# Leaving out a queue's repeated waits in a decoder layer with cross-attention and a mixture of experts

**Profile.** One profiled execution on the slowest core, in us unless ns is written; L12 is line 12 of the kernel. 1 busy time (PEld: TensorE's weight loads), 2 busy tenths in 40 slices (PEclk: granted clock), 3 DMA queues, 4 the chain that ended last, 5 costly groups with the idle time before them and its releaser, 6 DMA issues.

```text
span 281.6 us, 8739 instructions; the slowest of 8 cores (279.9 to 281.6 us)
## 1 busy us (share of the span) xinstructions
PE 259.8 (92%) x2747; PEld 150.7 (54%) x2747; DVE 224.1 (80%) x466; ACT 202.6 (72%) x312; POOL 116.8 (41%) x199
## 2 busy tenths in 40 slices
PE   7799987989899899999999999999999899989994
PEld 3656444433334435544344363354432789989993
DVE  1789575599679999888998988989876386798885
ACT  3477744857468578888989868789999577886730
POOL 8048253525105712201002877658885056321332
PEclk9799999999799999999999999999999999999999
DMA  6924240042502688300000222303110040004001
GB/s 137 315 96 115 66 90 0 3 107 53 129 3 58 104 172 167 84 2 2 2 2 2 74 78 81 111 2 107 47 40 0 17 136 3 0 2 152 3 0 40
DMA packets 12779, 18.35 MB, mean 65 GB/s; under 512 B 2992, under 2 KB 6976, under 8 KB 12736
## 3 DMA queue, kind: packets, MB, share of 16 engines
q1 hardware_dynamic: 12592, 17.63, 24.6%
q10 hardware_dynamic: 144, 0.16, 0.3%
HBM read 15.05 MB, written 2.74 MB: 63 GB/s over the span
## 4 chain that ended last, share of the span: by engine, by line
PE 78%; DVE 8%; issue 8%; ACT 3%; POOL 1%; DVEq 1%; POOLq 0%; ACTq 0%
PE ps L693 21%; PE ps L734 13%; PE ps L634 9%; DVE m_raw_c L1199 3%; PE ps L750 3%; PE ps L831 3%; PE ps L823 2%; PE ps L915 2%; PE ps L900 2%; PE ps L917 2%; PE ps L902 2%; PE ps L916 2%; PE ps L901 2%; PE ps L853 2%; PE ps L615 1%
## 5 line engine op out<-in xcount | busy, mean ns | idle before, releaser
L1032 ACT ACTIVATE pt<-ps 128x1024 f32<-128x1024 f32 (+2 forms) x122 | 115.8, 982 | 22.0 <-PE ps L634 9.2
L1199 DVE TENSOR_REDUCE m_raw_c<-ps 128x1 f32<-128x512 f32 x192 | 120.4, 684 | 12.3 <-PE ps L734 10.5
L693 PE MATMUL ps<-pt,vc 128*9 128x256 f32 (+1 forms) x832 | 62.3, 387 | 1.2 <-DVE m_raw_c L1199 0.4
L734 PE MATMUL ps<-kx,qx 64*128 64x512 bf16 x192 | 57.0, 380 | 2.5 <-DVE m_raw_c L1199 0.7
L634 PE MATMUL ps<-qx,kx 64*128 64x256 bf16 (+1 forms) x416 | 45.8, 271 | 1.5 <-ACT pt L1032 0.9
L734 PEld LDWEIGHTS ps<-kx,qx 64*128 64x128 bf16 x192 | 16.4, 93 | 35.5 <-issue 32.8
L1421 POOL TENSOR_TENSOR m_top<-mx,one 128x8 bf16<-128x8 f32 (+1 forms) x18 | 3.6, 200 | 71.3 <-DVE mx L1220 56.5
L634 PEld LDWEIGHTS ps<-qx,kx 64*128 64x128 bf16 (+1 forms) x416 | 19.6, 94 | 19.1 <-issue 15.4
L693 PEld LDWEIGHTS ps<-pt,vc 128*9 128x9 f32 (+1 forms) x832 | 15.6, 89 | 24.2 <-issue 18.8
L961 ACT ACTIVATE ht<-ps,wc 128x256 f32<-128x256 f32 x64 | 25.8, 473 | 2.9 <-PE ps L902 2.3
L1370 POOL TENSOR_TENSOR w_lo<-stage,w_hi 128x512 fp32r<-128x512 f32 x16 | 20.4, 1272 | 2.6 <-DVE m_raw_c L1199 0.4
(11 more groups left out here) (184 smaller groups left out, 447.4 us busy)
## 6 DMA issues: line engine op xcount, KB each, us to landing
stage<-in_w SPq DMA_DIRECT2D x16, 256.0 KB, 2.7
kx<-ck_scr SPq DMA_DIRECT2D x16, 150.1 KB
ck_scr<-k_part SPq DMA_DIRECT2D x18, 128.0 KB, 3.5
comb_rows<-comb_scr SPq DMA_DIRECT2D x8, 256.0 KB, 4.4
kx<-ck_scr SPq DMA_DIRECT2D x16, 100.1 KB
ctx_t<-in_ctx SPq DMA_DIRECT2D x6, 256.0 KB, 6.8
kx<-ck_scr SPq DMA_DIRECT2D x16, 50.0 KB
rows<-in_rows SPq DMA_DIRECT2D x1, 512.0 KB, 7.0
```

Source lines behind the costliest of these rows:

```text
L693: last = mm(o_ps[at:at + VC, q0:S], v[0:r, kt, g * HPG + 2 * j + hd, :], p[0:r, hd, k * nq:(k + 1) * nq], start=(tiles[0] == 0), stop=(kt ...
L734: last = mm(bank(op), qx[b][own, 2 * g + j, qt * P:(qt + 1) * P], kx[b][own, 2 * g + j, c * BANK:(c + 1) * BANK], start=True, stop=True)
L1032: av(pt[k % PT][0:r, :, 0:w], slot_banks(n)[0:r, :, 0:w], ACT.Exp, scale=SCALE).then_inc(exped, 1)
L1199: rmax(raw[:, c:c + 1], bank(op), AX.X).then_inc(emptied(op), 1)
```

**Starting point.**

| what | value |
|---|---|
| median of 3 runs | 284.05 us (283.37 to 284.2) |
| span of the profiled execution, slowest core | 281.6 us (cores: 279.9 to 281.6) |
| PE busy | 259.8 us, 92% |
| DVE busy | 224.1 us, 80% |
| ACT busy | 202.6 us, 72% |
| POOL busy | 116.8 us, 41% |
| mean granted TensorE clock, core by core | 0.988 to 1.000 |

**Task.**

```python
B, S, SE, D, H, FF, E, K = (16, 256, 1601, 128, 16, 512, 8, 2)   # B: 2 on each core; HD = D // H = 8

def _attn(q_in, k_in, v_in, wq, bq, wk, bk, wv, bv, wo, bo, causal):
    Q, Kp, V = ...                       # projections, reshaped to (B, S, H, HD)
    scores = jnp.einsum('bqhd,bkhd->bhqk', Q, Kp) / jnp.sqrt(jnp.float32(HD))
    if causal:
        scores = jnp.where(mask, scores, -jnp.inf)
    a = jax.nn.softmax(scores, axis=-1)
    return jnp.einsum('bhqk,bkhd->bqhd', a, V).reshape(Bq, Sq, Dm) @ wo + bo

def _moe(x, rw, rb, w1, b1, w2, b2):
    topw, topi = jax.lax.top_k(jax.nn.softmax(xf @ rw + rb, axis=-1), K)
    combine = ...                        # softmax of the two best, scattered to E columns
    h = jax.nn.gelu(jnp.einsum('td,edf->etf', xf, w1) + b1[:, None, :], approximate=False)
    eo = jnp.einsum('etf,efd->etd', h, w2) + b2[:, None, :]
    return jnp.einsum('etd,te->td', eo, combine)

x = _layernorm(x + _attn(x, x, x, ..., True), ln1_g, ln1_b)
x = _layernorm(x + _attn(x, encoder_output, encoder_output, ..., False), ln2_g, ln2_b)
x = _layernorm(x + _moe(x, router_w, router_b, e_w1, e_b1, e_w2, e_b2), ln3_g, ln3_b)
```

**Patch.** A small class stands between the program and four engines' queues (PE, ACT, DVE, POOL). It keeps, by semaphore, the highest number that this queue has waited for, and emits a wait only for a higher one. As counters only grow, an omitted wait would have passed at once. Nothing else of the program changes: the other waits stay instructions of their own, the operations and their order stay, and SyncE's queue is as it was. The other lines of the diff only take ScalarE's first DMA ahead of the wrapper and give instructions short names.

```diff
+class Queue:
+    def __init__(self, eng):
+        self.eng, self.seen = eng, {}
+
+    def wait_ge(self, s, n):
+        if self.seen.get(s.name, 0) >= n:
+            return
+        self.seen[s.name] = n
+        self.eng.wait_ge(s, n)
...
         @block.tensor
         def _(pe):
+            pe = Queue(pe)
...
         @block.scalar
         def _(act):
+            act.dma_start(wc[:, 0:WC_FIRST], a["wc"][:, 0:WC_FIRST]).then_inc(w_first, 16)
+            act = Queue(act)
             av, cp = nc.scalar.activation, nc.scalar.copy
-            act.dma_start(wc[:, 0:WC_FIRST], a["wc"][:, 0:WC_FIRST]).then_inc(w_first, 16)
...
         @block.vector
         def _(dve):
+            dve = Queue(dve)
...
         @block.gpsimd
         def _(pool):
+            pool = Queue(pool)
```

More of the change, by code:

```diff
@@ L1068, in _ @@
         def _(dve):
+            dve = Queue(dve)
             tt, ts, cp = nc.vector.tensor_tensor, nc.vector.tensor_scalar, nc.vector.tensor_copy
-            stt, rmax = nc.vector.scalar_tensor_tensor, nc.vector.reduce_max
-            nc.vector.memset(zeros[:].bitcast(F32), 0.0).then_inc(zeros_made, 1)
+            stt, rmax, rsum_of = nc.vector.scalar_tensor_tensor, nc.vector.reduce_max, nc.vector.reduce_sum
+            reduce, recip, memset = nc.vector.tensor_reduce, nc.vector.reciprocal, nc.vector.memset
+            bn_stats, bn_aggr = nc.vector.bn_stats, nc.vector.bn_aggr
+            memset(zeros[:].bitcast(F32), 0.0).then_inc(zeros_made, 1)
             def set_up(b):
-                nc.vector.memset(vs[b][:, :, :, HD], 1.0).then_inc(vs_made, 1)
-                nc.vector.memset(vc[b][:, :, :, HD], 1.0).then_inc(vc_made, 1)
+                memset(vs[b][:, :, :, HD], 1.0).then_inc(vs_made, 1)
+                memset(vc[b][:, :, :, HD], 1.0).then_inc(vc_made, 1)
             for b in range(B):
@@ L1148, in stats @@
                 for qt in range(QT):
-                    nc.vector.bn_stats(bst[z][:, b, qt, :], v[:, qt, :]).then_inc(y_stat[z], 1)
+                    bn_stats(bst[z][:, b, qt, :], v[:, qt, :]).then_inc(y_stat[z], 1)
                 dve.wait_ge(y_stat[z], QT * (b + 1))
-                nc.vector.memset(held[:], 0.0)
+                memset(held[:], 0.0)
                 for qt in range(QT):
-                    nc.vector.bn_aggr(mv[z][:, b, qt, :], bst[z][:, b, qt, :]).then_inc(mv_made[z], 1)
+                    bn_aggr(mv[z][:, b, qt, :], bst[z][:, b, qt, :]).then_inc(mv_made[z], 1)
             for op in PLAN:
@@ L1170, in _ @@
                     dve.wait_ge(last4_out, 1)
-                    nc.vector.memset(o_ps, 0.0).then_inc(o_zeroed, 1)
+                    memset(o_ps, 0.0).then_inc(o_zeroed, 1)
                 elif name == "k" and b == 0:
@@ L1230, in _ @@
                     r = rsum[side][:, b, i, :]
-                    nc.vector.reciprocal(r, v[:, :, HD]).then_inc(o_summed, 1)
+                    recip(r, v[:, :, HD]).then_inc(o_summed, 1)
                     dve.wait_ge(o_summed, O_TOK[op[1:]] + 1)
@@ L1268, in _ @@
                         dve.wait_ge(r_exp, 2 * b + 1)
-                        link(nc.vector.reduce_sum, best[:, 0, :], prob, AX.X)
-                        link(nc.vector.reciprocal, best[:, 0, :], best[:, 0, :])
+                        link(rsum_of, best[:, 0, :], prob, AX.X)
+                        link(recip, best[:, 0, :], best[:, 0, :])
                         link(tt, prob, prob, each(best[:, 0, :]), ALU.mult)
@@ L1280, in _ @@
                         k = (i - 4) // 2
-                        link(nc.vector.tensor_reduce, best[:, 2 * k + 1, :], place, AX.X, ALU.min)
+                        link(reduce, best[:, 2 * k + 1, :], place, AX.X, ALU.min)
                         link(tt, r_hot[:, b, k], io, each(best[:, 2 * k + 1, :]), ALU.is_equal)
@@ L1289, in _ @@
                         link(ts, tw[:, 2, :], tw[:, 1, :], 1.0, None, ALU.add)
-                        link(nc.vector.reciprocal, tw[:, 2, :], tw[:, 2, :])
+                        link(recip, tw[:, 2, :], tw[:, 2, :])
                         link(tt, tw[:, 3, :], tw[:, 1, :], tw[:, 2, :], ALU.mult)
@@ L1350, in _ @@
         def _(pool):
-            tt, memset = nc.gpsimd.tensor_tensor, nc.gpsimd.memset
+            pool = Queue(pool)
+            tt, memset, iota = nc.gpsimd.tensor_tensor, nc.gpsimd.memset, nc.gpsimd.iota
             made = sem("pool_zeroed")
@@ L1386, in _ @@
                 elif name == "prepare":
-                    nc.gpsimd.iota(iota8[:], pattern=[[1, E]], base=-E, channel_multiplier=0,
+                    iota(iota8[:], pattern=[[1, E]], base=-E, channel_multiplier=0,
                                    allow_small_or_imprecise_dtypes=True)
```

**Estimate beforehand.** The prediction took the matrix engine to bound the kernel (PE busy 259.8 of 281.6 us, 78% of the last chain). Its one sized term, 2.3 us off for PE's repeats, led to 281.8 us, 8 in 10 between 278.8 and 284.3 us.

**Outcome.** New time over old: 0.9928, so faster.

The changed kernel takes 282.85 us (median of 14 runs, 281.4 to 283.75), the kernel before in the same comparison 284.46 us (14 runs, 283.37 to 285.38). The ratio is 0.9928, with a 95% interval of 0.9908 to 0.9947: 0.0072 x 284.46 = 2.05 us faster; the medians alone differ by 1.61 us. Medians here take in all runs of a kernel, and ratios leave out the few in which one die ran some per cent longer at a lower clock. The profiled execution took 282.97 us, its slowest core 280.3 us.

The account below looks back on a forecast made before the run.

Parts of the forecast that it names:

- That PE's queue pays, and not the others: Most repeats lie in PE's queue, about 170; ACT repeats a few tens, DVE and POOL few.
- How many entries go: On PE about 122 repeats, one for each exponential, and an estimated 50 more for transpositions' banks, about 170 in all.
- What one costs, and where: Each of PE's about 170 repeats costs 0.04 us, a third exposed: 170 x 0.04 / 3 = 2.3 us.
- That DVE caps the gain: DVE, with 224.1 us of work in the same stages as PE, caps any further gain; no size given.

**Why the prediction came out in time and missed in place.**

The forecast was a gain of 2.3 us, to 281.8 us. Measured was a ratio of 0.9928 (0.9908 to 0.9947), 2.05 us, and 282.85 us. The direction and the size held, the size in part by luck, as two errors cancelled. Four of the steps behind them are to be judged apart. Gains "in the traces" are those of the stretch from the first matmul on the cross-attention's keys to the last matmul of the program, on cores whose clock stayed full; there the whole change brings 1.88 us.

**That PE's queue pays, and not the others: right in the main.** With the 74 repeats of ACT, DVE and POOL left out alone, the kernel took 284.37 us, ratio 0.9996 (0.9972 to 1.002), and gained nothing in the traces. It did shorten the expert stage (first expert matmul to last matmul) from 55.61 to 55.43 us, but the stages ahead grew by as much.

**How many entries go: half right.** The forecast had about 170 on PE, 122 for exponentials and 50 for banks. The 122 is exact. The rest is 136 (77 for banks, 59 for other counters that the forecast did not name), so PE loses 258. These were mis-sized, and among them are the entries that mattered most.

**What one costs, and where: wrong.** The forecast gave every repeat the same price, a third exposed at 0.04 us, neither of them read from a row. That is 13 ns on average, so that 122 of 170 parts of the gain would have come from the waits for exponentials. The two errors, too few entries and too high a price, cancelled: 1.9 us over 258 entries is 7 ns. The price is not even either. A passed wait took 106 ns of PE's queue in the trace before, start to start. Alone under streaming matmuls it costs next to nothing: leaving out the 99 repeated waits for exponentials ahead of the sums gave a ratio of 0.9984 (0.9961 to 1.0008) and 0.35 us in the traces, and doubling them cost 0.7 us, 7 ns apiece. In two rows of four, which outlasted the matmuls in flight, it cost its full time, as the next paragraph shows.

**The main cause of the gain** is that PE's queue no longer works through passed waits at places where they outlast the matmuls in flight. With the change in force but the 99 waits ahead of the sums put back, 1.79 of the 1.88 us were still there. The largest part shown by itself is eight waits for value banks ahead of the first sums of each sequence's cross-attention, four at about 74 us and four at about 153 us. With only these eight left out, and the other 324 repeats kept, the kernel took 283.3 us, ratio 0.996 (0.993 to 0.9991). The step to the sums shortened by 0.45 and 0.47 us there, against 4 x 0.106 = 0.42 us. With the eight doubled the steps grew by 0.42 and 0.36 us, and the kernel took 1.0031 times as long (1.0002 to 1.0059). The eight account for 0.7 of the 1.88 us. About 0.2 us more is the expert stage, which took 55.42 us after the change, as it did with only ACT, DVE and POOL changed. The remaining 1.0 us falls by subtraction to PE's other repeats. The traces show it in further steps of about 0.1 to 0.2 us, some of them taken back just behind; these were not taken apart, and that they too come from rows is not shown.

Of a wait's time the profile showed less than half. The Trainium skill, Perfetto Trace Analysis, section Sequencer-only Instruction, says that the profiler reports only the execution of such an instruction, with fetching and decoding ahead of it and the semaphore's push behind it left out. The trace agrees: 51 ns shown, 106 ns from one start to the next. The Trainium skill, Advanced Engine Details and Errata, section Network/Comms, puts the reading of a semaphore by a sequencer at 50 to 100 ns on trn2. The 106 ns here are what a whole entry takes, just above that range; the reading alone is not measured in any run.

**That DVE caps the gain: not shown.** PE's idle time ahead of the sums fell, and ahead of maxima and scores it rose. Before and after, on core 6 (groups of PE: busy us, mean ns, idle us before with what ended it):

```profile
L693 PE MATMUL ps<-pt,vc 128*9 128x256 f32 (+1 forms) x832 | 61.1, 381 | 1.2 <-DVE m_raw_c L1199 0.4 <-issue 0.4
L734 PE MATMUL ps<-kx,qx 64*128 64x512 bf16 x192 | 56.8, 378 | 2.5 <-DVE m_raw_c L1199 0.7 <-ACT qx L940 0.5 <-ACT qx L1024 0.3
L634 PE MATMUL ps<-qx,kx 64*128 64x256 bf16 (+1 forms) x416 | 45.8, 271 | 1.5 <-ACT pt L1032 0.9
```

```profile
L708 PE MATMUL ps<-pt,vc 128*9 128x256 f32 (+1 forms) x832 | 61.2, 381 | 0.1
L749 PE MATMUL ps<-kx,qx 64*128 64x512 bf16 x192 | 57.5, 378 | 2.9 <-DVE m_raw_c L1218 0.7 <-ACT qx L956 0.6 <-ACT qx L1040 0.3
L649 PE MATMUL ps<-qx,kx 64*128 64x256 bf16 (+1 forms) x416 | 46.6, 271 | 1.7 <-ACT pt L1048 1.1 <-issue 0.2
```

The sums give 1.1 us of idle time, maxima and scores take 0.6 us back. Of that 0.6 us hardly any is put down to DVE, whose share ahead of the maxima stays at 0.7 us; what grew is mostly put down to ACT's casts and exponentials and to issue. No run changed DVE's work alone.

**What to carry to other kernels.**

Don't price queue entries by their number: look for places where several waits stand in a row ahead of one instruction, and compare the row (here 0.106 us for each on PE) with what is still streaming when it begins. Here eight waits in two rows were worth 0.7 us and 99 single ones 0.35 us. A stretch of idle time that the profile puts down to another engine can be the queue working through waits that passed long ago; the records of the waits' own line show it. A step that is shorter between two traces proves little until a run with that part alone shows that nothing after it grows.

**What was not expected.**

The granted clock fell to half, 1.2 GHz, for 3.4 us from about 73 to 76 us on, near the first row's place, on some cores and not on others. In the profiled executions it was four of eight cores before, seven of eight with the eight waits doubled, two of eight each with only the 99 waits ahead of sums left out, with only those doubled, and with only ACT, DVE and POOL changed, one of eight without the eight waits, and none after or with only the waits ahead of sums put back. Mean granted clock and busy times in 72 to 78 us, one core with the fall and one without (columns: stretch, its length, busy us of PE, PEld, DVE, ACT and POOL, clock, DMA share, GB/s), before (cores 0 and 6) and then with the eight waits doubled (cores 0 and 7):

```profile
72.00:78.00 6.00, 5.41 (x38) 1.94 (x38) 4.32 (x10) 1.38 (x2) 0.93 (x5) 0.72 0.45 95
...
72.00:78.00 6.00, 4.88 (x47) 2.05 (x44) 4.67 (x10) 2.10 (x3) 0.93 (x5) 1.00 0.63 122
```

```profile
72.00:78.00 6.00, 4.68 (x36) 1.22 (x34) 3.47 (x7) 2.10 (x3) 0.93 (x5) 0.72 0.62 120
...
72.00:78.00 6.00, 4.46 (x41) 2.03 (x41) 4.86 (x12) 1.58 (x3) 0.93 (x5) 1.00 0.55 99
```

On core 0 before, the fall began at 72.6 us, as the row of waits did, and PE had stood idle for 0.39 and 0.48 us in the three microseconds ahead of it; so the row is not shown to be the cause.

A core with the fall took 1.1 to 1.6 us longer from the first key matmul to the last matmul before, against the median of the cores without it, and 1.3 to 1.6 us longer than the one such core with the eight waits doubled. The change had a fall of its own in exchange: from about 57 us on the clock stood at half for 3.4 us on two of eight cores after, on four of eight with the 99 waits put back and on five of eight with only ACT, DVE and POOL changed, and on no core of the five other kernels at that place. It cost 0.8 to 1.0 us there. As the device time is that of the slowest core, these falls may be part of what the ratio shows beyond the traces' 1.88 us; eight cores of one execution each can't settle it.
